# Another order of the last two quarters on all engines of a fused adaLN transformer and ternary-FFN kernel

## What was changed

Arithmetic and results stay; order, buffers and the engine of some steps change.

- The second tile of the gated product `h` gets a buffer of its own; of the hidden layer of the feed-forward only the later half now shares its place with `h`, and with its first tile alone.
- In the eight woven units, output projection, `z` products and scores change places; FFN1 is one piece of eight tiles behind the output projection; both turns of the quantised `h` follow each other. Casts to the high part move from VectorE to ScalarE, the squares and the small additions of epsilon move (the latter to GpSimd).
- In the last unit FFN1 of quarter 2 is six tiles ahead of the attention and two behind it; half of FFN2 of quarter 2 goes behind the transposes of quarter 3; the last products of quarter 1 go behind the `z` products of quarter 2.
- In the end, FFN2 of quarter 3, `z` of quarter 2 and the turns alternate; `z` uses three pairs of banks instead of two; GpSimd makes low parts of the hidden layer instead of the rounding of quarter 2's inputs; all halves of the last tiles are rounded on VectorE and converted on ScalarE.

The diff, cut (runs of removed lines that stand in the listing above are left out):

```diff
+        h_odd = sb("h_odd", [P, MLP])
+        hf_parts = [work[:, i * MLP:(i + 1) * MLP].rearrange("p (m t) -> p m t", m=MT // 2) for i in (1, 0)]
+        h_tiles = [work[:, 0:MLP], h_odd[:, :]]
         xg = work[:, MLP:MLP + 4 * D].rearrange("p (s i d) -> p s i d", s=2, i=2)
...
-        late_z_banks = (wide_bank, proj_bank)
+        END_Z = [(b, t, c) for b in (NQ - 2, NQ - 1) for t in range(2) for c in range(2)]
+        end_z_banks = (proj_bank, att_bank, proj_bank, att_bank, proj_bank, att_bank, wide_bank, proj_bank)
         end_ffn1_bank = (att_bank[1], att_bank[0])
-        end_half_bank = ((turn_bank, out_bank), wide_bank)
+        end_half_bank = ((out_bank, wide_bank[0]), proj_bank)
+        end_last_bank = (att_bank, (wide_bank[1], turn_bank))
...
                 attend(u - 1)
+                if a >= 0:
+                    q_turn(a, 0)
                 v_unit(u, 1)
-                if a >= 0:
-                    q_turn(a, 0)
-                score(u)
-                if a >= 0:
-                    q_turn(a, 1)
+                out_proj(u - 1, 0)
+                if a >= 0:
                     pe.wait_ge(at_lo_made, 2 * u)
                     z_product(a, 0, 0)
-                out_proj(u - 1, 0)
-                if a >= 0:
-                    pe.wait_ge(h_ready, 4 * a + 1)
+                out_proj(u - 1, 1)
+                if a >= 0:
                     z_product(a, 0, 1)
-                out_proj(u - 1, 1)
-                if a >= 0:
-                    pe.wait_ge(h_ready, 4 * a + 2)
+                score(u)
+                if a >= 0:
+                    q_turn(a, 1)
                     z_product(a, 1, 0)
 
                 u = u + 1
                 qk_unit(u, 0)
                 if a >= 0:
-                    pe.wait_ge(h_ready, 4 * a + 3)
                     z_product(a, 1, 1)
-                for h in range(1, HG):
-                    qk_unit(u, h)
+                qk_unit(u, 1)
+                qk_unit(u, 2)
                 if b >= 0:
                     x2_turn(b)
+                qk_unit(u, 3)
                 v_unit(u, 0)
                 attend(u - 1)
                 v_unit(u, 1)
                 score(u)
...
+                out_proj(u - 1, 0)
+                if u < NU - 1:
+                    out_proj(u - 1, 1)
+                    if b >= 0:
+                        pe.wait_ge(at_lo_made, 2 * u)
+                        ffn1(b, range(MT))
+                    if a >= 0:
+                        for t in range(2):
+                            hq_turn(a, t, hq_bf[a])
+                        last_of_pair(a, b)
+                    if b >= 0:
+                        for t in range(2):
+                            ffn2(b, t)
 
 
             a, b = NQ - 2, NQ - 1
+            pe.wait_ge(at_lo_made, 2 * (NU - 1))
+            ffn1(a, range(0, 6))
+            out_proj(NU - 2, 1)
+            attend(NU - 1)
+            ffn1(a, range(6, MT))
+            hq_turn(a - 1, 0, hq_bf[a - 1])
+            for t in range(2):
+                out_proj(NU - 1, t)
+            hq_turn(a - 1, 1, hq_bf[a - 1])
+            ffn2(a, 0)
             for t in range(2):
                 end_x2_turn(b, t)
+            ffn2(a, 1)
             ffn1(b, range(MT), end_ffn1_bank, True)
-            for j in range(3):
-                end_ffn2(b, j)
+            end_ffn2(b, 0)
             q_turn(a, 0)
-            pe.wait_ge(out_ready, 2 * a)
-            z_product(a, 0, 0, late_z_banks[0])
+            end_ffn2(b, 1)
+            end_z(0)
+            end_z(1)
+            end_ffn2(b, 2)
+            q_turn(a, 1)
             end_ffn2(b, 3)
-            q_turn(a, 1)
-            z_product(a, 0, 1, late_z_banks[1])
+            end_z(2)
+            end_z(3)
+            last_of_pair(a - 1, a)
             q_turn(b, 0, out_bank)
-            for c in range(2):
-                pe.wait_ge(h_ready, 4 * a + c + 1)
-                z_product(a, 1, c, late_z_banks[c])
-            for c in range(2):
-                pe.wait_ge(h_ready, 4 * a + c + 3)
-                z_product(b, 0, c, late_z_banks[c])
+            end_z(4)
+            end_z(5)
             q_turn(b, 1, out_bank)
...
+            end_z(6)
+            end_z(7)
+            half_rows = (hq_bf[b], late_rows)
...
+            hq_turn(a, 0, late_hq[0])
+            end_last(0)
+            hq_turn(a, 1, late_hq[1])
+            half_turn(0, 0)
+            half_turn(0, 1)
+            end_last(1)
             for i in range(2):
...
             a, b = NQ - 2, NQ - 1
-
-            def h_split(j):
-                m = slice(2 * j, 2 * j + 2)
-                h_high(b, j)
-                dve.wait_ge(h_hi_made, (MT // 2) * b + j + 1)
-                dve.tensor_tensor(h_lo[:, m, :], hf[:, m, :], h_hi[:, m, :].bitcast(F32), ALU.subtract).then_inc(h_lo_made, 1)
-
             residual(b, late_xa)
             residual_stats(b, late_xa)
             x2_norm(b, late_xa)
             end_x2_scale(b)
             ffn_residual(a)
...
+            h_high(b, 0)
+            n = quantise_weigh(a, 0, xa, late_xg)
+            ffn_after(n)
+            quantise_round(a, 0, quantise_amax(0, late_xg), late_xg)
+            h_high(b, 1)
+            h_high(b, 2)
+            dve.wait_ge(h_hi_made, (MT // 2) * b + 3)
+            dve.tensor_tensor(h_lo[:, 4:6, :], hf(4, 2), h_hi[:, 4:6, :].bitcast(F32), ALU.subtract).then_inc(h_lo_dve, 1)
+            dve.wait_ge(x_weighted, 1)
+            n = quantise_amax(1, late_xg)
+            h_high(b, 3)
+            quantise_round(a, 1, n, late_xg)
+            for c in range(2):
+                hidden(a, 0, c, end_z_banks[c], late_h)
             ffn_residual(b, out_bank, late_xa)
             n = quantise_weigh(b, 0, late_xa)
-            quantise_mean(b, 0)
+            hidden(a, 1, 0, end_z_banks[2], late_h)
             ffn_after(n)
             quantise_round(b, 0, quantise_amax(0))
+            hidden(a, 1, 1, end_z_banks[3], late_h)
+            dve.wait_ge(x_weighted, 2)
+            quantise_round(b, 1, quantise_amax(1))
+            outputs(a - 1)
+            dve.wait_ge(h_weighted, 1)
+            hidden_scales(a, 0, hidden_max(0, late_h[0]), hq_scaled)
             for c in range(2):
-                hidden(a, 0, c, late_z_banks[c], late_h)
-            n = quantise_weigh(b, 1, late_xa)
-            quantise_mean(b, 1)
-            ffn_after(n)
-            quantise_round(b, 1, quantise_amax(1))
+                hidden(b, 0, c, end_z_banks[4 + c])
+            dve.wait_ge(h_weighted, 2)
+            hidden_scales(a, 1, hidden_max(1, late_h[1]), hq_scaled)
             for c in range(2):
-                hidden(a, 1, c, late_z_banks[c], late_h)
-
-            half = slice(MC, MLP)
-            last_row, rounded = late_weighted[:, 1, :], h_sb[:, 1, half]
+                hidden(b, 1, c, end_z_banks[6 + c])
+            half = [slice(i * MC, (i + 1) * MC) for i in range(2)]
             for t in range(2):
...
+                dve.wait_ge(h_ready, 4 * b + 2 * t + 2)
+                n = weigh(h_tiles[t][:, half[1]], g3_row[:, half[1]], late_weighted[:, t, half[1]])
+                dve.wait_ge(h_weighted, 3 + t)
+                ffn_after(n)
+                n = hidden_scales(b, t, hidden_max(t, late_weighted[:, t, :]))
+                ffn_after(n)
+                for i in range(2):
+                    rows = late_weighted[:, t, half[i]]
+                    dve.tensor_scalar(rows, rows, hqscale[:, b % 2, t:t + 1], ROUND, ALU.mult, ALU.add).then_inc(hq_rounded, 1)
+            for i, src in enumerate((*end_last_bank[0], *end_last_bank[1])):
+                dve.wait_ge(last_mm, 2 * a + i + 1)
+                output(a + i // 2, i % 2, src[:, 0:D])
...
+            def h_high(b, j):
+                act.wait_ge(gelu_done, MT * b + 2 * j + 2)
+                if b >= 1:
+                    act.wait_ge(ffn2_mm, 2 * b)
+                act.copy(h_hi[:, 2 * j:2 * j + 2, :], hf(2 * j, 2)).then_inc(h_hi_made, 1)
 
...
+                    for j in range(2):
+                        gelu(b, j)
+                        h_high(b, j)
+                    if a >= 0:
+                        convert_hidden(a, 0)
+                    gelu(b, 2)
+                    h_high(b, 2)
+                    if u == NU - 1:
+                        for p in range(2):
+                            at_high(u, p)
+                    gelu(b, 3)
+                    if u < NU - 1:
+                        h_high(b, 3)
+                    if a >= 0:
+                        keep_hq(a, 0, hqt_bf[a][0])
+                        convert_hidden(a, 1)
+                    if u == NU - 1:
+                        h_high(b, 3)
+                    if a >= 0:
+                        keep_hq(a, 1, hqt_bf[a][1])
 
 
...
-            gelu(b, range(0, 4), end_ffn1_bank)
-            for t in range(2):
-                square(a, t)
-            gelu(b, range(4, MT), end_ffn1_bank)
+            gelu(b, 0, end_ffn1_bank)
+            square(a, 0)
```

(126 more changed lines are left out.)

406 lines of the change are left out of this document (152 added, 254 removed).

## The program it belongs to

```python
x1 = ln(x) * (1 + scale1) + shift1
q, k, v = split(x1 @ qkv_w + qkv_b)                 # 16 heads of 128
x = x + gate1 * (softmax(q k^T / sqrt(128)) v @ out_w + out_b)
x2 = ln(x) * (1 + scale2) + shift2
x = x + gate2 * (gelu(x2 @ ffn_w1 + ffn_b1) @ ffn_w2 + ffn_b2)   # hidden 1024
# linear_bit(x, w, g): act_quant(g * x / rms(x)) @ ternary(w).T; act_quant rounds to 127 / max|row|
swish = silu(linear_bit(x, w1, g1))
h = swish * linear_bit(x, w2, g2)                   # 1024 wide
return x_in + linear_bit(h, w3, g3)
```

## Where the time went without the edit

| | before |
|---|---|
| median of 3 runs | 379.78 us (378.91 to 382.54) |
| the profiled execution | 378.31 us, its span 376.5 us |
| granted TensorE clock, mean | 0.968 |
| TensorE busy | 337.2 us, 90% of the span |
| weight loads busy | 300.5 us, 80% |
| VectorE busy | 236.9 us, 63% |
| ScalarE busy | 174.4 us, 46% |
| GpSimd busy | 131.3 us, 35% |

### Profiler output for the unedited kernel

One profiled execution on the slowest core, in us unless ns is written; L12 is line 12 of the kernel. 1 busy time (PEld: TensorE's weight loads), 2 busy tenths in 40 slices (PEclk: granted clock), 3 DMA queues, 4 the chain that ended last, 5 costly groups with the idle time before them and its releaser, 6 DMA issues. The chain is left out here.

```text
span 376.5 us, 9694 instructions
## 1 busy us (share of the span) xinstructions
PE 337.2 (90%) x4155; PEld 300.5 (80%) x4155; DVE 236.9 (63%) x476; ACT 174.4 (46%) x339; POOL 131.3 (35%) x98
## 2 busy tenths in 40 slices
PE   8999999999999999999998989999999898666343
PEld 8988899999999899899898868889777797552132
DVE  3788667556779525345844667955589745937545
ACT  1224544464153652642441747645564721445642
POOL 2784205005636626530322104151031423703730
PEclk9999999999999999999999999999999999986857
DMA  7977900400274401000100001001010002000001
GB/s 252 334 212 230 308 4 2 142 2 2 61 221 143 145 26 59 30 2 2 57 3 2 28 21 40 2 30 28 3 56 3 1 3 83 2 0 0 0 1 58
DMA packets 20835, 24.42 MB, mean 65 GB/s; under 512 B 1780, under 2 KB 18328, under 8 KB 20792
## 3 DMA queue, kind: packets, MB, share of 16 engines
q1 hardware_dynamic: 20416, 23.50, 19.9%
q10 hardware_dynamic: 376, 0.30, 0.2%
HBM read 22.68 MB, written 1.11 MB: 63 GB/s over the span
## 5 line engine op out<-in xcount | busy, mean ns | idle before, releaser
L1506 ACT ACTIVATE q_t<-proj_banks,bias_cols 128x256 f32<-128x256 f32 x64 | 30.5, 477 | 70.4 <-PE proj_banks L538 70.3
L538 PE MATMUL proj_banks<-x_hi,w_hi 128*128 128x256 f32 x256 | 53.5, 291 | 1.9 <-ACT k_t L1506 0.9
L538 PE MATMUL proj_banks<-x_lo,w_hi 128*128 128x256 f32 x256 | 51.9, 284 | 0.0
L538 PE MATMUL proj_banks<-x_hi,w_lo 128*128 128x256 f32 x256 | 51.8, 284 | 0.0
L538 PEld LDWEIGHTS proj_banks<-x_hi,w_hi 128*128 128x128 f32 x256 | 40.5, 194 | 3.3 <-issue 1.4
L538 PEld LDWEIGHTS proj_banks<-x_lo,w_hi 128*128 128x128 f32 x256 | 40.2, 193 | 0.0
L538 PEld LDWEIGHTS proj_banks<-x_hi,w_lo 128*128 128x128 f32 x256 | 40.1, 193 | 0.0
L1089 DVE TENSOR_TENSOR v_sb<-proj_banks,bv_row 128x512 f32<-128x512 f32 x32 | 21.8, 685 | 24.1 <-PE wide_banks L616 24.0
L616 PEld LDWEIGHTS att_banks<-probs_t,v_sb 32*128 32x128 f32 x512 | 29.8, 186 | 7.3 <-issue 7.3
L616 PE MATMUL att_banks<-probs_t,v_sb 32*128 32x32 f32 x512 | 31.6, 272 | 1.8 <-issue 1.8
L1506 ACT ACTIVATE k_t<-proj_banks,bias_cols 128x256 f32<-128x256 f32 x64 | 30.2, 471 | 0.0
(11 more groups left out here) (253 smaller groups left out, 819.7 us busy)
## 6 DMA issues: line engine op xcount, KB each, us to landing
stage<-in_L_cond_qkv_w SPq DMA_DIRECT2D x16, 256.0 KB, 4.0
gate<-gate_rows_scratch SPq DMA_DIRECT2D x48, 64.0 KB, 2.3
stage<-in_L_cond_qkv_w SPq DMA_DIRECT2D x4, 512.0 KB, 4.1
stage<-in_L_cond_out_w SPq DMA_DIRECT2D x4, 512.0 KB, 4.3
work<-in_L_ffn_w SPq DMA_DIRECT2D x2, 1024.0 KB, 9.3
xin<-in_x SPq DMA_DIRECT2D x7, 256.0 KB, 2.9
bv_row<-in_L_cond_qkv_b SPq DMA_DIRECT2D x4, 256.0 KB, 5.0
work<-in_L_cond_ada_w SPq DMA_DIRECT2D x1, 1024.0 KB, 9.5
```

Of the source, the lines that this page charges most:

```text
L538: mm = pe.matmul(dst, l, r, start=start and i == 0, stop=stop and i == len(seq) - 1)
L1506: act.activation(dst[:, h, :], proj_bank[h % 2][:, s * QT:(s + 1) * QT], ACT.Identity, bias=bias_cols[:, c:c + 1]).then_inc(qk_kept, 1)
```

## Forecast, written ahead of the run

Up to about 306 us TensorE was taken as the limit, after that a chain round all engines. The terms -2.5 - 2 - 5.1 + 1.5 + 0.5 = -7.6 us gave 372.2 us, range 365.0 to 378.0.

## Timing with the edit

Run time went down by 2.8%.

| | before | after |
|---|---|---|
| median, same chip | 381.07 us (378.91 to 382.54) | 369.69 us (369.42 to 372.3) |
| ratio | | 0.972, 95% interval 0.965 to 0.979 |
| the profiled execution | 378.31 us, its span 376.5 us | 369.42 us, its span 367.5 us |
| granted TensorE clock, mean | 0.968 | 0.981 |

The kernel became 2.8% faster. Run again beside the experiments, the changed kernel took 372.93 us where the kernel before took 379.48 (ratio 0.981), and over its eight runs it took 371.1 us (median; 369.42 to 373.06). The kernel before took 379.5 us over all its 44 runs (median; 376.94 to 382.54), so that the 381.07 of the table is high for it: over all runs the gain is 8.4 us, 2.2%, and in the table 11.4.

The account below looks back on a forecast made before the run.

Parts of the forecast that it names:

- First term: Before the last quarter's feed-forward: VectorE's 3.28 us wait and 0.88 us of outputs move later, half of FFN2 fills in; -2.5 us.
- Second term: TensorE's 2.9 us wait for the hidden layer's second cast shrinks, quarter 2's z products go between FFN2's parts; -2 us.
- Third term: Last chain: GpSimd's 2.36, 1.49 and 1.24 us mostly run beside quarter 3's feed-forward, quarter 2's gated product ready before; -5.1 us.
- Fourth term: In the end VectorE takes over roundings in a long serial order, and quarter 1's last products and outputs land there; +1.5 us.
- Fifth term: Third pair: both turns of the quantised hidden rows together, so TensorE waits for ScalarE's copy and conversion; +0.5 us net.
- strongest way to the other side: Longer ScalarE order holds TensorE in both woven pairs, GpSimd slows VectorE in the end: 385 us; slower by over 1%: 0.08.
- The same rival's other half: In the end GpSimd's low parts slow VectorE, helping eat the gains; no size of its own within the 385 us.

## Afterwards

### Why the total came out as predicted and several of its terms did not

**The main cause.** The kernel took 369.7 us instead of 381.1 (over all runs 371.1 instead of 379.5) in the main because, in the end, steps whose inputs were ready no longer stand in an in-order queue behind a step that waits. Two such places are shown, each put back alone. First, the products of quarter 2's second tile, with its silu and gated product, now go ahead of the turn of quarter 3's first tile, for whose rows TensorE must wait. Put behind it again, TensorE idled 6.27 us there instead of 3.89, VectorE's stretch from the reading of FFN2 to the last gated product went from 19.0 to 22.5 us, and the kernel took 375.5 us. Second, VectorE does the two outputs of quarter 2 behind the maximum and scale of the very last tile. Put ahead of them again, VectorE waited 2.67 us for TensorE with the last tile's rows ready, its stretch from the last gated product to the last scale went from 6.8 to 10.4 us, and the kernel took 374.9 us. The changed kernel took 371.1 us over all its runs, so the two are worth some 4.4 and 3.8 us. The strict order of these queues is what the Trainium skill states in "TensorE: Matmul & The Clock Gate", section "Architectural detail: the array is 16× 32×32, not 1× 128×128": ScalarE and VectorE are strict FIFO. The traces agree: a ready weighing stood behind a waiting output on VectorE (4.30 us before, 2.67 us in the run with the outputs put back), and none overtook.

A third such place shows in the traces, and no run put it back. In the kernel before, VectorE had the gated product of the last tile behind the maximum of the tile before, for which it waited 2.32 us, so that the product ran 6.7 us after its silu was done (353.3 to 359.99). ScalarE had the square of that product ahead of the copy of quarter 2's first turned tile, and did the copy 4.9 us after TensorE had finished that turn (356.95 to 361.82). TensorE's wait of 6.01 us ended with this copy. In the changed kernel the gated product and the copy stand ahead, and the wait for the copy is 1.19 us.

**The total.** Forecast were 372.2 us and a range of 365 to 378; the changed kernel's runs lie between 369.4 and 373.1. That the sum of the terms, -7.6 us, is nearer to the truth than its parts is luck in good part, as they erred in opposite directions: the end gained 11.6 us in the profiled runs where the forecast had -8.1 for it (-2.5 - 2 - 5.1 + 1.5), and the units ahead of it lost several us where it had 0.5.

**First term: quarter 1's last products and outputs, and half of FFN2, leave the entry, -2.5 us.** The wait of 3.28 us did go, and the outputs came without a wait 37 us later. Put back alone, FFN1 of quarter 3 began 2.9 us later, but the kernel took 373.3 us, and that cannot well be told from the unchanged kernel's 369.4 to 373.1. The mechanism held; how much of it reaches the end is not settled, between nothing and 3 us.

**Second term: VectorE no longer held in tiny operations, and quarter 2's products between the parts of FFN2, -2 us.** The half about VectorE was wrong in its reason: it was still held (a scale operation of 1.30 us on two columns, another of 1.10). TensorE's wait of 2.9 us for the high part went all the same: the cast now stands ahead of the second tile's scale operations in VectorE's queue (324.99, the first of those at 328.42) and no longer behind them (326.58, the first at 323.69). The half about the alternation is small: with all of FFN2 ahead of quarter 2's products the kernel took 372.9 us, and in the profiled runs, at the same mean clock, 1.3 us more. From the start of FFN1 to the reading of FFN2 the change saved 2.9 us in all.

**Third term: GpSimd's weighing, rounding and half weighing leave the last chain, -5.1 us.** This is the step that failed in its mechanism. The forecast had quarter 2's gated product ready before quarter 3's feed-forward ends; only its first tile was (334.0, against 335.4 for VectorE's reading of FFN2), and its second tile was ready at 343.3. Two weighings of 2.3 us and a rounding of 1.1 us of GpSimd are on the last chain of the changed kernel too. What did leave it is the half weighing of 1.24 us, with the 2.32 us that VectorE waited for it. And GpSimd's order has slack: with its weighing of quarter 2's first tile put behind quarter 3's work the kernel took 373.3 us, within 1 us of the 372.9 of the unchanged kernel on that chip. The place was right, the end behind the reading of FFN2, where 8.8 us went (5.4, 2.8 and 0.6). They went, as far as runs show it, through the order of TensorE's and VectorE's steps. The forecast read the durations on the chain, which name the pieces and not the queue order that put them there; the row that gave it away, VectorE's 4.30 us in front of an output with the weighing of the last tile next in its queue, it did not use.

**Fourth term: roundings on VectorE and quarter 1's remainder in the end, +1.5 us.** Putting quarter 1's outputs back took 0.8 us off VectorE's stretch there. The two roundings that VectorE took over from GpSimd took 0.62 and 1.58 us; what they cost the total was not tried separately.

**Fifth term: both turns of the quantised hidden rows together in the third pair, +0.5 us.** It was mis-sized most. TensorE waited 4.01 us there for ScalarE's conversion, and 1.07 and 1.76 us in two other units for VectorE's scores: 6.8 us of new waits, and FFN2 of quarter 2 began 4.6 us later. With the third pair's order and the scores of the first two pairs put back the kernel took 367.5 us, and FFN2 began 2.6 us sooner. The forecast's strongest way to the other side, a longer ScalarE order with the casts between the gelus that holds TensorE, thus did happen, mostly in one pair, and cost 2.4 to 3.6 us of the 12.8 us by which 385 us lies over the forecast. The forecast's 0.5 us leaves out the four casts of 0.62 us ahead of the second conversion, in a stretch in which ScalarE has no gap, and the part of FFN1 that no longer stands between the two turns; which of the two costs more was not run.

**The same rival's other half**, that GpSimd slows VectorE in the end, showed too, and more than before the change (some 2.5 us there, by the same count). While GpSimd ran, an addition on VectorE took 2.05 us instead of 0.69, a subtraction 1.65 instead of 0.69, two roundings 1.58 and 1.62 instead of 0.62, and three scale operations 0.85, 1.30 and 1.10 instead of 0.23, 0.23 and 0.14: 6.9 us in all, 2.4 of them behind the reading of FFN2. It did not eat the gain; what it cost the total was not run. With GpSimd's weighing moved away from the addition, which then took 0.69 us, VectorE's stretch was 0.9 us longer and not shorter.

**What stays open.** With quarter 1's last products and all of quarter 2's FFN2 put back ahead of quarter 3's transposes, all of quarter 3's FFN2 ahead of quarter 2's products, quarter 2's second tile behind quarter 3's turn, and GpSimd's weighing of quarter 2 behind quarter 3's, the kernel took 376.2 us, 5.1 over the changed kernel. With quarter 2's outputs put back alone it took 3.8 us more than the changed kernel. If these add, that is 5.1 + 3.8 = 8.9 us; that they add was not run. The gain was 8.4 us over all runs (379.5 to 371.1) or 11.4 in the first comparison (381.1 to 369.7), and the woven order hides a further loss of up to 3.6 us (371.1 to 367.5). So about 3.1 to 6.1 us of gain (8.4 or 11.4, and 3.6, less 8.9) have no run behind them. The third place above, the third pair of banks, the second buffer for the gated product, and roundings on VectorE instead of GpSimd are what is left for it.

### What to carry to other kernels

In a tail where every engine waits for the others, go through each in-order queue and ask at every wait what stands behind it that was ready already; move that ahead. Put outputs and other work that nobody waits for behind the step that feeds the last chain. When work moves to an engine with low average load, look at the stretch that it lands in for an unbroken run of instructions, and count all of them up to the step that another engine waits for.

### What the runs showed of the hardware

One VectorE addition of 128x512 with both inputs in SBUF took 2.05 us while a GpSimd multiplication ran. Timeline of the kernel after, both engines:

```profile
335.27 2.35 POOL L1921 TENSOR_TENSOR late_h<-late_h,g_row 128x1024 f32<-128x1024 f32 x1 [2.99 <-ACT work L1597]
```

```profile
335.39 0.69 DVE L1215 TENSOR_TENSOR work<-out_bank,gate 128x512 f32<-128x512 f32 x1 [1.38 <-PE out_bank L542]
336.12 2.05 DVE L1217 TENSOR_TENSOR late_xa<-late_xa,work 128x512 f32<-128x512 f32 x1
```

It ended 0.55 us behind GpSimd's, and the multiplication just before it, which has one input in PSUM, ran beside GpSimd in 0.69 us. In the run with GpSimd's multiplication moved away the same addition took 0.69 us. The Trainium skill, "SBUF — State Buffer", section "Who interferes with whom", says that a VectorE instruction with two SBUF inputs contends with a GpSimd instruction that reads SBUF, and one with at most one SBUF input outside the two-port modes does not. These three numbers agree.

Four products of 128x512 took 1.02 us at the high of the clock's two levels (2.4 GHz) and 1.87 to 1.91 us after TensorE had stood 3.89 or 6.27 us for rows of quarter 3, and the granted clock of 344 to 348 us in the kernel after was 0.50. By these rows such a wait of TensorE in the tail cost more than its length: 0.85 to 0.89 us more for each four products that stood behind it. That the clock has these two levels is also what the Trainium skill says in "TensorE: Matmul & The Clock Gate", section "What's actually happening"; the durations agree, at nearly 1 to 2.
